# Storing each result tile in two transfers of 64 rows, from two queues

## The chip, the cores and the metric

The kernel runs on the 8 cores of one Trainium2 chip. Each core computes 256 of the 2048 output rows. The metric is the device time of the slowest core in microseconds (us). Before the change it is 61.11 us, the median of 3 runs (60.88 to 61.35).

## The reference

The reference is one layer of a graph attention network followed by a quantised feed-forward block, on `x` of 4 graphs x 512 rows x 512 columns:

```python
x = x + gat(ctx, adjacency=layernorm(x))           # two GAT layers, 8 heads of 64
x = x + bitlinear(silu(bitlinear(layernorm(x), W1)), W2)
# bitlinear: activations rounded to 8 bits per row, weights to -1, 0, 1 by their mean
```

A core's output is 256 rows x 512 fp32, that is 512 KB, in HBM.

## The kernel before

A core's 256 rows are two tiles of 128 rows (`OT = 2`), one row on each of the 128 partitions of the on-chip buffer. `one_neighbour` computes the layer for inputs in which each row has one dominating neighbour. Five engine programs, written out by hand and joined by semaphores, do the work: attention first, then the weights' rounding (`w1q`, `w2q`), the first matrix product and SiLU into `hidden`, its rounding and transposing, and last the second product, `project` (L764), in PSUM. SP starts nearly all loads and then has nothing more to do until the result.

The end is short. `result(t)` on DVE (L1105) scales the PSUM sum of tile t, adds the residual, writes `res[:, t, :]` (128 partitions x 512 fp32, 256 KB) and raises `outr[t]`. ACT waits for `outr[0]` and starts the store of tile 0 (L955). SP waits for `outr[1]` and starts the store of tile 1 (L577). Each store raises its own semaphore, `stored[t]`, by 16 when it has landed.

Beside that, POOL computes a verdict: whether the one-neighbour form is allowed for this input. All five engines wait for `verdict_ready`, read the verdict with a register load (L1214) and branch (L1224) past the general code (`general_attention`, `feed_forward`) that would otherwise run. Here every engine jumps. SP alone then waits for both `stored` semaphores (L1225), and this wait is the last instruction of the program in the trace. In the traces, queue q10 carries what ACT starts, q1 what SP starts; q8 and q14 carry instructions that the engines fetch ("instruction" in the table of queues).

Of the kernel before, what the change touches and what calls it, by code (L numbers as in the profile page):

```python
# [15 lines left out]
P = 128  # L16
# [5 lines left out]
OT = OWN // P  # L22
# [387 lines left out]
def one_neighbour(nc, A, wq, wdeq, ident, ident16, verdict, verdict_ready, stored, sb, pb, sem):  # L410
# [50 lines left out]
    res = sb("result", [P, OT, D], FP32)  # L461
# [27 lines left out]
    out_v = A["out"].rearrange("(t p) d -> p t d", p=P)  # L489
# [23 lines left out]
    def each(name, n=OT):  # L513
        return [sem(f"s_{name}{i}") for i in range(n)]
# [20 lines left out]
    f2, outr = (each(n) for n in ("f2_", "outr"))  # L535
# [22 lines left out]
    def sync_program(sp):  # L558
        def load(i, n):
            at, width = FF_LOADS[n]  # L560
            stretch = A[("ff1", "ff2")[i]][P * at:P * (at + width)].rearrange("(p c) -> p c", p=P)
            sp.dma_start(raw[i][:, at:at + width], stretch).then_inc(ff_in[i][n], 16)

        for t in range(RT):
            sp.dma_start(X[:, t, :], A["x"][t * P:(t + 1) * P]).then_inc(x_in[t], 16)  # L565
        sp.dma_start(ctxp[:], A["ctxp"]).then_inc(ctx_in, 16)
        sp.dma_start(w0[:], A["w0"]).then_inc(w0_in, 16)
        for n in range(1):
            load(0, n)
        for c in range(KD):  # L570
            sp.dma_start(w1[:, c], A["w1"][c]).then_inc(w1_in[c], 16)  # L571
        for n in range(1, len(FF_LOADS)):
            load(0, n)
        for n in range(len(FF_LOADS)):
            load(1, n)
        sp.wait_ge(outr[1], 1)
        sp.dma_start(out_v[:, 1, :], res[:, 1, :]).then_inc(stored[1], 16)  # L577

    def gpsimd_program(pool):
        link = Chain(pool, pchain)  # L580
# [248 lines left out]
    def scalar_program(act):  # L829
# [20 lines left out]
        def round_piece(i, j):  # L850
            assert j in ROUND[i]["act"]
            act.wait_ge(scaled[i], 1)
            nc.scalar.activation(piece(wqi, i, j), piece(raw, i, j), ACT.Copy,  # L853
                                 scale=wscale[:, i:i + 1]).then_inc(rounded[i]["act"], 1)
# [96 lines left out]
        round_piece(1, 2)  # L951
        copy_hT(1, 0)
        round_piece(1, 0)
        act.wait_ge(outr[0], 1)
        act.dma_start(out_v[:, 0, :], res[:, 0, :]).then_inc(stored[0], 16)  # L955

    def vector_program(dve):
        link = Chain(dve, chain)
# [227 lines left out]
        result(1)  # L1186

    sync_program(nc.sync)
    gpsimd_program(nc.gpsimd)
    tensor_program(nc.tensor)  # L1190
    scalar_program(nc.scalar)
    vector_program(nc.vector)


def attention_and_feed_forward(nc, A):
    with ExitStack() as ctx:
        def scope(c):
            return (lambda n, s, d: c.enter_context(nc.sbuf_tensor(n, s, d)),
                    lambda n, s, d: c.enter_context(nc.psum_tensor(n, s, d)),
                    lambda n: c.enter_context(nc.semaphore(n)))  # L1200
        sb, pb, sem = scope(ctx)
        ident = sb("ident", [P, P], FP32)
        ident16 = sb("ident16", [P, P], FP16)
        verdict = sb("verdict", [1, 1], mybir.dt.int32)
        wq = [sb("w1q", [P, KD * FF], BF16), sb("w2q", [P, KF * D], BF16)]
        wdeq = sb("w_dequant", [P, 2], FP32)
        verdict_ready = sem("verdict_ready")
        stored = [sem(f"stored{i}") for i in range(OT)]
        with ExitStack() as c:
            one_neighbour(nc, A, wq, wdeq, ident, ident16, verdict, verdict_ready, stored, *scope(c))  # L1210

        for eng in (nc.sync, nc.gpsimd, nc.tensor, nc.scalar, nc.vector):
            eng.wait_ge(verdict_ready, 1)
        proved = nc.values_load(verdict[0:1, 0:1], min_val=0, max_val=1)  # L1214
        with nc.If(proved == 0):
            nc.sync.wait_ge(stored[0], 16)
            nc.sync.wait_ge(stored[1], 16)
            nc.all_engine_barrier()
            x2 = sb("x2", [P, OT, D], FP32)
            with ExitStack() as c:  # L1220
                general_attention(nc, A, x2, ident, *scope(c))
            with ExitStack() as c:
                feed_forward(nc, A, x2, wq, wdeq, ident16, *scope(c))
        nc.sync.wait_ge(stored[0], 16)  # L1224
        nc.sync.wait_ge(stored[1], 16)  # L1225


# [54 lines left out]
```

## Time and profile before

| | |
|---|---|
| median of 3 runs | 61.11 us (60.88 to 61.35) |
| the profiled execution, its own time | 60.55 us |
| its span, slowest core (core 3) | 59.2 us |
| spans of the other cores | 57.8 to 58.3 us |
| busy shares on core 3 | PE 79%, DVE 71%, ACT 67%, POOL 52% |
| stores of tile 0 and tile 1, from issue to landing | 3.4 and 3.6 us |

The span goes from the first to the last instruction of a core. The profiled execution's time is 1.35 us longer than the span of its slowest core; what lies around the span is not in the trace of that core's own instructions. "DMA" is the mean busy share of the core's 16 DMA engines, and GB/s what they moved. A share of a queue is the time that its packets took, as a part of what 16 engines have in the stretch: in a stretch of 0.1 us, 100% are 1.6 us of one engine's time, so that a single packet of 1.4 us that starts there shows as 90%.

### The profile page before, as it was taken

The numbers are of one execution on the slowest core, as the hardware profiler recorded it, in microseconds if no ns is written. First come the engines' busy times: TensorE is split into PE (matmuls) and PEld (weight loads), VectorE is DVE, ScalarE is ACT, GpSimd is POOL, SyncE is SP. The second block draws the span as 40 slices with busy tenths as digits, with TensorE's granted clock in tenths as the row PEclk, the third lists the DMA queues.
The fourth block names the chain that finished last, engine by engine and source line by source line (L and its number), as shares of the span: only waits on it lengthen the run. The fifth ranks groups of instructions, "written<-read, shape, count | busy, mean of one in ns | idle before, by whom it ended". The sixth has DMA issues, their size and how long they took to land.

```text
span 59.2 us, 765 instructions; the slowest of 8 cores (57.8 to 59.2 us)
## 1 busy us (share of the span) xinstructions
PE 46.9 (79%) x212; PEld 22.1 (37%) x212; DVE 42.0 (71%) x88; ACT 39.7 (67%) x66; POOL 31.0 (52%) x53
## 2 busy tenths in 40 slices
PE   0999999797589999915984999999576999999000
PEld 0332637457244433303411534443352664342000
DVE  3244291811999999999999479978999999935500
ACT  1809044632999599699999927999999999600000
POOL 4730039999987887000898894000598009882000
PEclk9999999999999999999755559999999999999999
DMA  0899898999999999999999998500000000000451
GB/s 0 209 190 199 222 249 327 334 326 274 341 296 319 324 382 334 357 306 330 332 363 338 313 319 277 212 10 0 0 0 0 0 0 0 0 0 0 170 180 37
DMA packets 4330, 11.64 MB, mean 197 GB/s; under 512 B 481, under 2 KB 481, under 8 KB 4322
## 3 DMA queue, kind: packets, MB, share of 16 engines
q1 hardware_dynamic: 4176, 11.28, 61.3%
q10 hardware_dynamic: 146, 0.26, 1.3%
q8 instruction: 3, 0.05, 0.4%
q14 instruction: 5, 0.04, 0.3%
HBM read 11.02 MB, written 0.52 MB: 195 GB/s over the span
## 4 chain that ended last, share of the span: by engine, by line
DVE 26%; PE 22%; DMA 19%; SPq 11%; ACT 7%; POOL 6%; issue 3%; DVEq 0%; ACTq 0%
DMA ff_raw<-in_ff 19%; PE bank_pair L764 12%; DVE w_sums L979 9%; PE bank_pair L749 6%; SPq L571 4%; POOL h_rounded L644 4%; ACT hidden L892 4%; SPq L565 4%; ACT w2q L847 4%; PE bank_pair L756 3%; DVE x_after_attention L1013 2%; DVE x_absmax L1026 2%; DVE h_block_max L1072 2%; DVE gat_out L1007 2%; POOL w2q L637 2%
## 5 line engine op out<-in xcount | busy, mean ns | idle before, releaser
L672 PE MATMUL bank_pair<-clock_fill 128*128 128x512 bf16 x40 | 12.9, 459 | 1.4 <-DVE clock_fill L1120 1.4
L749 PE MATMUL bank_pair<-w1q,xqT 128*128 128x512 bf16 x32 | 9.2, 443 | 1.0 <-DVE w1q L1068 1.0
L979 DVE TENSOR_REDUCE w_sums<-ff_raw 128x1 f32<-128x1024 f32 (+1 forms) x7 | 7.9, 1136 | 0.1
L712 PE MATMUL bank_pair<-w,hT 128*128 128x512 f32 x16 | 7.1, 597 | 0.9 <-DVE hT L1001 0.9
L637 POOL TENSOR_SCALAR w1q<-ff_raw,w_scale 128x1024 int16<-128x1024 f32 x4 | 5.0, 1258 | 4.7 <-DVE w_scale L1057 4.7
L764 PE MATMUL bank_pair<-w2q,hqT 128*128 128x512 bf16 x32 | 7.4, 379 | 0.1
L672 PEld LDWEIGHTS bank_pair<-clock_fill 128*128 128x128 bf16 x40 | 4.3, 113 | 6.9 <-issue 3.6
L586 POOL TENSOR_TENSOR hidden<-hidden 128x1024 f32<-128x1024 f32 (+8 forms) x9 | 6.1, 679 | 0.7
L592 POOL TENSOR_TENSOR hidden<-x_graph 128x2048 f32<-128x2048 f32 x1 | 3.6, 3600 | 4.9 <-DMA x_graph<-in_x 4.9
L749 PEld LDWEIGHTS bank_pair<-w1q,xqT 128*128 128x128 bf16 x32 | 3.4, 111 | 6.2 <-issue 3.7
L853 ACT ACTIVATE w2q<-ff_raw,w_scale 128x1024 int16<-128x1024 f32 x5 | 5.7, 1154 | 0.0
L836 ACT ACTIVATE other_than_largest<-x_graph,top 128x512 bf16<-128x512 f32 x4 | 2.8, 718 | 4.2 <-DVE top L963 4.2
L963 DVE MAX8 top<-x_graph 128x8 f32<-128x512 f32 x4 | 2.7, 688 | 3.9 <-DMA x_graph<-in_x 3.9
L644 POOL TENSOR_SCALAR h_rounded<-hidden,h_absmax 128x1024 f16<-128x1024 f32 x2 | 2.2, 1118 | 6.0 <-DVE h_absmax L1079 6.0
L847 ACT ACTIVATE w2q<-ff_raw 128x1024 bf16<-128x1024 f32 (+1 forms) x6 | 5.4, 902 | 0.0
L892 ACT ACTIVATE hidden<-bank_pair,x_dequant 128x1024 f32<-128x1024 f32 x4 | 4.3, 1107 | 1.6 <-PE bank_pair L749 1.6
L1072 DVE TENSOR_REDUCE h_block_max<-hidden 128x1 f32<-128x1024 f32 x4 | 4.8, 1216 | 0.7 <-ACT hidden L892 0.7
L847 ACT ACTIVATE w1q<-ff_raw 128x1024 bf16<-128x1024 f32 (+1 forms) x5 | 4.8, 963 | 0.4 <-DMA ff_raw<-in_ff 0.4
L712 PEld LDWEIGHTS bank_pair<-w,hT 128*128 128x128 f32 x16 | 2.9, 189 | 4.6 <-issue 4.5
L764 PEld LDWEIGHTS bank_pair<-w2q,hqT 128*128 128x128 bf16 x32 | 2.9, 97 | 3.8 <-issue 0.5
L756 PE MATMUL bank_pair<-ident,h_rounded 128*128 128x128 f16 x32 | 2.4, 220 | 1.6 <-POOL h_rounded L644 1.6
L831 ACT ACT_TABLE_LOAD x2 | 2.6, 1283 | 1.3 <-PEq L1269 1.3
(104 smaller groups left out, 83.2 us busy)
## 6 DMA issues: line engine op xcount, KB each, us to landing
ff_raw<-in_ff SPq DMA_DIRECT2D x14, 512.0 KB, 14.7
w<-in_w SPq DMA_DIRECT2D x5, 256.0 KB, 8.8
x_graph<-in_x SPq DMA_DIRECT2D x4, 256.0 KB, 4.2
ff_raw<-in_ff SPq DMA_DIRECT2D x4, 256.0 KB, 15.6
ctx<-in_ctxp SPq DMA_DIRECT2D x1, 266.0 KB, 7.1
out<-result ACTq DMA_DIRECT2D x1, 256.0 KB, 3.4
out<-result SPq DMA_DIRECT2D x1, 256.0 KB, 3.6
b<-in_b ACTq DMA_DIRECT2D x1, 2.0 KB
```

The source lines that it names most:

```text
L586: link(nc.gpsimd.tensor_tensor(rows[:, :, 0:width], rows[:, :, 0:width], rows[:, :, width:2 * width], ALU.add))
L637: nc.gpsimd.tensor_scalar(piece(wqi, i, j), piece(raw, i, j), wscale[:, i:i + 1], 0.0, ALU.mult, ALU.add).then_inc(rounded[i]["pool"], 1)
L644: nc.gpsimd.tensor_scalar(h16[:, t, h], hid[:, t, h], ham[:, t, 2:3], ROUND16, ALU.mult, ALU.add).then_inc(hq[t][half], 1)
L672: nc.tensor.matmul(unused, fill[:, 0:P], fill[:], start=True, stop=True)
L712: last = nc.tensor.matmul(ps_g[t], hT[:, c * OWN + t * P:c * OWN + (t + 1) * P], w1[:, c, :], start=False, stop=(c == KD - 1))
L749: last = nc.tensor.matmul(ps_1[t][f], xqT[:, t, kc, :], w1q[:, f, kc, :], start=(kc == 0), stop=(kc == KD - 1))
L764: last = nc.tensor.matmul(ps_out[t], hqT[:, t, kc, :], w2q[:, kc, :], start=(kc == PROJECT[t][0] * per), stop=(kc == (PROJECT[t][-1] + 1) ...
L847: nc.scalar.activation(halves(wq, i, first, count), halves(raw, i, first, count), ACT.Abs, accum_out=wsums[:, i, n:n + 1]).then_inc(summed ...
L853: nc.scalar.activation(piece(wqi, i, j), piece(raw, i, j), ACT.Copy, scale=wscale[:, i:i + 1]).then_inc(rounded[i]["act"], 1)
L892: nc.scalar.activation(hid[:, t, 2 * pair * D:2 * (pair + 1) * D], src[:], ACT.Silu, scale=xdq[:, t:t + 1]).then_inc(silu[t], 1)
L979: nc.vector.tensor_reduce(wsums[:, i, n:n + 1], halves(raw, i, first, count), AX.X, ALU.add, apply_absolute_value=True).then_inc(summed[i] ...
L1072: nc.vector.tensor_reduce(hmx[:, t, pair:pair + 1], hid[:, t, 2 * pair * D:2 * (pair + 1) * D], AX.X, ALU.max, apply_absolute_value=True). ...
```

## The change

Both queues now store half of each tile. SP waits for `outr[0]` and stores partitions 0 to 63 of tile 0, then waits for `outr[1]` and stores partitions 0 to 63 of tile 1. ACT does the same with partitions 64 to 127. `stored[t]` is raised by both halves, so SP's last wait is for 32 instead of 16. The bytes are the same.

```diff
 def sync_program(sp):
...
-        sp.wait_ge(outr[1], 1)
-        sp.dma_start(out_v[:, 1, :], res[:, 1, :]).then_inc(stored[1], 16)
+        for t in range(OT):
+            sp.wait_ge(outr[t], 1)
+            sp.dma_start(out_v[0:P // 2, t, :], res[0:P // 2, t, :]).then_inc(stored[t], 16)
...
 def scalar_program(act):
...
-        act.wait_ge(outr[0], 1)
-        act.dma_start(out_v[:, 0, :], res[:, 0, :]).then_inc(stored[0], 16)
+        for t in range(OT):
+            act.wait_ge(outr[t], 1)
+            act.dma_start(out_v[P // 2:P, t, :], res[P // 2:P, t, :]).then_inc(stored[t], 16)
...
-        nc.sync.wait_ge(stored[0], 16)
-        nc.sync.wait_ge(stored[1], 16)
+        nc.sync.wait_ge(stored[0], 32)
+        nc.sync.wait_ge(stored[1], 32)
```

ACT's program at its end, before. `hqT` is the transposed hidden tile that the second product reads, `w2q` the rounded weights, `s_outr0` and `s_outr1` the semaphores of the two results:

```order
L898 ACTIVATE hqT<-bank_pair 128x1024 [waits s_hTt1_0]
L853 ACTIVATE w2q<-ff_raw,w_scale 128x1024 [waits s_scaled1]
L955 DMA out<-result 128x512 [waits s_outr0]
L1214 TENSOR_LOAD verdict [waits verdict_ready]
L1224 COMPARE_AND_BRANCH
```

And now:

```order
L899 ACTIVATE hqT<-bank_pair 128x1024 [waits s_hTt1_0]
L854 ACTIVATE w2q<-ff_raw,w_scale 128x1024 [waits s_scaled1]
L957 DMA out<-result 64x512 [waits s_outr0]
L957 DMA out<-result 64x512 [waits s_outr1]
L1216 TENSOR_LOAD verdict [waits verdict_ready]
L1226 COMPARE_AND_BRANCH
```

ACT's load of the verdict and its branch now stand behind the wait for the second result.

SP's program at its end, as a difference:

```order
 L562 DMA ff_raw<-in_ff 128x1024 x7
 L562 DMA ff_raw<-in_ff 128x512 x2
-L577 DMA out<-result 128x512 [waits s_outr1]
-L1214 TENSOR_LOAD verdict [waits verdict_ready]
-L1214 ISA x2
-L1224 COMPARE_AND_BRANCH
+L578 DMA out<-result 64x512 [waits s_outr0]
+L578 DMA out<-result 64x512 [waits s_outr1]
+L1216 TENSOR_LOAD verdict [waits verdict_ready]
+L1216 ISA x2
```

SP has one store more, ahead of the one that it had; what follows keeps its place behind the second result.

## Rows read from the trace of the kernel before

**Rows 1.** The page: span, and what the DMA engines moved in 40 slices.

```profile
span 59.2 us, 765 instructions; the slowest of 8 cores (57.8 to 59.2 us)
...
GB/s 0 209 190 199 222 249 327 334 326 274 341 296 319 324 382 334 357 306 330 332 363 338 313 319 277 212 10 0 0 0 0 0 0 0 0 0 0 170 180 37
```

**Rows 2.** Spans and granted clock of three cores.

```profile
core 0: 58.3 us, clock 0.989
...
core 3: 59.2 us, clock 0.942
...
core 5: 58.3 us, clock 0.995
```

**Rows 3.** The chain of waits, its last pieces: start, length, what.

```profile
51.85 2.77 PE bank_pair L764 x12
...
54.72 0.75 DVE result L1105
```

**Rows 4.** SP's own waits, 53 us to the end: total, times, longest.

```profile
SPq L1225 <- DMA out<-result: 2.4, 1, 2.4
```

**Rows 5.** The timeline from 50 us: start, length, engine, line, operation.

```profile
53.85 1.61 DVE L1105 SCALAR_TENSOR_TENSOR result<-bank_pair,h_absmax,x_after_attention 128x512 f32<-128x512 f32 x2 [1.55 <-PE bank_pair L764]
54.63 0.38 ACTq L955 DMA_DIRECT2D out<-result  x1
55.49 0.35 SPq L577 DMA_DIRECT2D out<-result  x1
```

**Rows 6.** The page's DMA issues: KB, us from issue to landing.

```profile
out<-result ACTq DMA_DIRECT2D x1, 256.0 KB, 3.4
out<-result SPq DMA_DIRECT2D x1, 256.0 KB, 3.6
```

**Rows 7.** DMA engines of core 3 by stretch, engines' columns first, then clock, share, GB/s.

```profile
55.25:55.50 0.25, 0.00 (x0) 0.00 (x0) 0.22 (x1) 0.00 (x0) 0.00 (x0) 1.00 0.04 16
55.50:55.75 0.25, 0.00 (x0) 0.00 (x0) 0.00 (x0) 0.00 (x0) 0.00 (x0) 1.00 0.78 311
55.75:56.00 0.25, 0.00 (x0) 0.00 (x0) 0.00 (x0) 0.00 (x0) 0.00 (x0) 1.00 0.94 369
...
56.75:57.00 0.25, 0.00 (x0) 0.00 (x0) 0.00 (x0) 0.00 (x0) 0.00 (x0) 1.00 1.15 344
57.00:57.25 0.25, 0.00 (x0) 0.00 (x0) 0.00 (x0) 0.00 (x0) 0.00 (x0) 1.00 0.26 82
...
57.75:58.00 0.25, 0.00 (x0) 0.00 (x0) 0.00 (x0) 0.00 (x0) 0.00 (x0) 1.00 0.15 57
...
58.25:58.50 0.25, 0.00 (x0) 0.00 (x0) 0.00 (x0) 0.00 (x0) 0.00 (x0) 1.00 0.06 25
58.50:58.75 0.25, 0.00 (x0) 0.00 (x0) 0.00 (x0) 0.00 (x0) 0.00 (x0) 1.00 0.06 25
```

**Rows 8.** Packets by queue, core 3, 55.4 to 56.3 us: packets, MB, share.

```profile
q10 hardware_dynamic: 131, 0.25, 70.9%
```

**Rows 9.** Fetched instructions, core 3, stretches of 0.1 us from 56.35 and 56.75.

```profile
q14 instruction: 1, 0.01, 47.2%
...
q14 instruction: 1, 0.01, 84.7%
```

**Rows 10.** Fetched instructions, core 3, 55.05 to 55.10, and 28.0 to 28.2 us.

```profile
q8 instruction: 1, 0.02, 180.6%
...
q14 instruction: 1, 0.01, 9.7%
```

**Rows 11.** Branches past the general code, and ACT's verdict load: duration, start.

```profile
L1214 ACTq TENSOR_LOAD <-verdict x1: 472/472/472, 55.1 to 55.1; - x1
...
L1224 POOLq COMPARE_BRANCH  x1: 45/45/45, 54.1 to 54.1; - x1
L1224 PEldq COMPARE_BRANCH  x1: 3854/3854/3854, 54.1 to 54.1; - x1
L1224 DVEq COMPARE_BRANCH  x1: 76/76/76, 55.3 to 55.3; - x1
L1224 ACTq COMPARE_BRANCH  x1: 54/54/54, 55.6 to 55.6; - x1
```

**Rows 12.** DMA engines of core 0 by stretch, the last three with stored rows.

```profile
57.25:57.50 0.25, 0.00 (x0) 0.00 (x0) 0.00 (x0) 0.00 (x0) 0.00 (x0) 0.50 0.19 74
57.50:57.75 0.25, 0.00 (x0) 0.00 (x0) 0.00 (x0) 0.00 (x0) 0.00 (x0) 0.50 0.15 57
57.75:58.00 0.25, 0.00 (x0) 0.00 (x0) 0.00 (x0) 0.00 (x0) 0.00 (x0) 0.50 0.05 16
```

**Rows 13.** Packets by queue, core 5, 57.0 to 57.2 and 57.2 to 57.9 us.

```profile
q10 hardware_dynamic: 3, 0.00, 5.5%
...
q1 hardware_dynamic: 12, 0.02, 7.7%
```

More of the change, by code:

```diff
@@ L1223, in attention_and_feed_forward @@
                 feed_forward(nc, A, x2, wq, wdeq, ident16, *scope(c))
-        nc.sync.wait_ge(stored[0], 16)
-        nc.sync.wait_ge(stored[1], 16)
+        nc.sync.wait_ge(stored[0], 32)
+        nc.sync.wait_ge(stored[1], 32)
 def kernel(**inputs):
```

## The prediction

> **What bounds the kernel now.** I read the page first, then the spans of the cores, then the chain of waits backwards from the end, and then only the last five microseconds. The page [rows 1] shows that DMA is idle from about 40 us until the stores: nothing that the change touches lies before the results. The spans [rows 2] show core 3 as the last, by 0.9 us, so it gives this execution's time. Its chain ends in the last matrix products and the second `result`, from 54.72 to 55.47 [rows 3]. After that SP waits 2.4 us for a store to land [rows 4], up to 59.1. All the change can move lies between the first result, near 54.6, and the end.
>
> Where do these 4.5 us go? The two results take 1.61 us together; ACT starts tile 0's store at 54.63 and SP tile 1's at 55.49, each within 0.04 us of its result [rows 5]. They land 3.4 and 3.6 us later [rows 6], tile 1's at 59.1. The first rows move about 0.85 us after the issue: 16 GB/s in the quarter before 55.50, then 311 [rows 7]. In full flow the share is 0.94 at 369 GB/s [rows 7], so one transfer already occupies all 16 DMA engines, and one 2 KB row takes about 0.08 us of an engine: 131 packets at 70.9% of 16 x 0.9 us is 10.2 us, over 131 [rows 8]. A tile of 128 rows is 8 rows per engine, 0.65 us. That is how the bulk goes: tile 1's is over near 57.1, when the flow falls from 344 to 82 GB/s [rows 7].
>
> But the end comes 2 us later. From 57.25 on only two or three engines are still storing, and from 58.25 to 58.75 a single one, at 25 GB/s [rows 7]. What holds these up are fetched instructions. Every engine that jumps past the general code fetches its next instructions over a DMA engine that also carries rows of the stores. There are three such fetches. One of 16 KB starts near 55.08 and takes 1.44 us (180.6% of 0.8 us); two of 8 KB start near 56.4 and 56.8 and take 0.76 and 1.36 us (47.2% and 84.7% of 1.6 us), against 0.31 us for one of the same size at 28 us (9.7% of 3.2 us) [rows 9, 10]. Rows waiting on such an engine leave after the fetch. By order of their branches [rows 11] I give the first to POOL or PE (54.2 plus 0.9), the second to DVE (55.40 plus 1.0), the third to ACT (55.61 plus 1.2). The last one fits the end: 56.80 + 1.36 = 58.16, and 8 rows of 0.08 us make it 58.8; the 0.35 us that are left to 59.15 pass between the last row and SP's wakening.
>
> **The change part by part.** The halves: 128 rows become 2 x 64. Whether one queue or two starts them, all rows go to the same 16 engines, 4 + 4 per tile and engine instead of 8, the same 0.65 us, if a half is spread over the engines as a whole is. Cost between 0 and a doubling of each packet; I take 0.1 us, since the single measured packet is near 0.08 us under full flow [rows 8] and nothing in the trace shows 64-row transfers. The trace has no gain to offer here either: one transfer fills the engines.
>
> The two added issues: SP's 0.35 us for tile 0 lies in its wait for tile 1's result, which comes 0.86 us after tile 0's; ACT's second issue of 0.38 us runs beside SP's [rows 5]. They add nothing; without that cover each would put 0.35 us before tile 1's first row. The number of landing signals doubles, from 32 to 64 small packets; I count nothing, as they stand between rows on engines that have 0.65 us of work in a 0.86 us interval.
>
> The moved part is ACT's branch. Its second store waits for the second result, so it is issued at 55.49 instead of ACT being free at 55.02. Behind it are queued ACT's verdict load (0.47 us) and its branch, 0.60 us from issue to jump now; they end near 55.49 + 0.38 + 0.60 = 56.47 instead of 55.61. Nobody waits for ACT after that within the program. Its fetch moves with it, by 0.86 us, from 56.8 to about 57.6. Then the bulk of tile 1, over near 57.1, is past ACT's DMA engine, and the fetch holds up no rows.
>
> What that frees: on core 3 the single late share, 58.80 back to the next ones. Those are DVE's (56.4 + 0.76 = 57.15, with 8 rows and company, about 58.2) and the first fetch's (56.52 plus 16 rows, of which the first go slowly beside the bulk, about 58.2): the flow of 57 GB/s at 57.75 to 58.00 [rows 7] is these two. So 0.6 us at most. On core 0 three late shares end within one another's reach: 74, 57, 16 GB/s up to 57.9 [rows 12]; to remove one gives 0.05 us. On core 5 the last share is the first fetch's: at 57.0 to 57.2 it still sends tile 0's rows, three q10 packets with the landing signal, and then has tile 1's eight to go, among the 12 q1 packets that remain [rows 13]; removing ACT's gives nothing there. DVE's and the first fetch stay where they are, because their branches do not move. They are late next, on every core.
>
> The sum, on the profiled execution: 60.55 us, of which 59.2 is core 3's span. With its own 0.6 us it would be 59.95; with the 0 to 0.05 us of the two other cores, 60.5. That execution is 0.56 us below the median of the runs, and which core is slowest, and by which fetch, is not the same each time. I take a gain of 0.2 us, nearer to the two cores than to the one, less 0.1 us for the halves: 61.11 - 0.1 = **61.0 us**.
>
> **The rivals.** *Halves in each other's way (slower).* If a transfer of 64 partitions moves slower than half of one of 128, each row may take up to twice 0.08 us. A tile then takes up to 1.3 us instead of 0.65, the first tile is not out before the second begins, and the first fetch's engine has 16 rows behind 56.5 on core 3 at up to 0.16: 59.1 instead of 58.2, or 0.3 us past the end of now. ACT's fetch at 57.6 then falls into tile 1's stretch (55.47 + 0.85 + two tiles' rest, up to 58.1) and holds up to 4 rows there: 57.6 + 1.36 + 0.33 = 59.3, 0.5 us past. With the slow first rows added I price it at 0.3 to 0.7 us: 61.4 to 61.8, middle 61.55. It decides where tile 1's bulk lasts more than about 1.1 us. For it: the first fetch's rows do go slowly beside others. Against it: in whole tiles all 16 engines keep 0.08 us. The Trainium skill, *SBUF — State Buffer*, section "Can I just issue two DMAs to hit both halves?", speaks for it: rows 0 to 63 and rows 64 to 127 each reach only half of the buffer's DMA ports, and two such transfers, issued together, were only 6% faster than one. With that page's 27.2 GB/s per port, 8 ports and 256 KB my estimate is 1.2 us a tile instead of 0.65; no run here shows it yet.
>
> *The late share goes for good (faster).* If the slowest core is usually slowest because of ACT's fetch, as core 3 here, the whole 0.6 us come: 60.5. For it: the one core that is 0.9 us behind the rest has such a share. Against: cores 0 and 5 gain 0.05 and nothing.
>
> *Another fetch ends last (no change).* If the third fetch is DVE's and not ACT's, or DVE's becomes longer, the end stays: 61.1.
>
> **How the numbers follow.** Forecast 0.50, at 61.0 with its own range 60.8 to 61.3; halves in each other's way 0.22; late share gone 0.15; another fetch last 0.13. About 1% (0.61 us) is what a measurement of this kernel can tell from no change: below 60.50 or above 61.72. Half of the faster rival and a little of the forecast lie below, 0.10; two fifths of the slower one and a little spread lie above, 0.11; the rest, 0.79, is within. A range of 60.5 to 61.7 leaves out about 0.09 on each side.
>
> **What would show it.** In the profile of the changed kernel: four stores of 128 KB; ACT's branch about 0.86 us later relative to the second result; a third fetch starting after the bulk has gone, with at most two engines storing after it. Right also if the flow of tile 1's bulk is again near 340 to 370 GB/s and lasts 0.65 to 0.8 us. It is wrong in the halves' price if a stretch of full flow shows well under 300 GB/s with all engines busy or single rows of 0.15 us, and wrong on the fetches if the last share still follows ACT's. It would be wrong as a whole if the time from the second result to SP's wakening, 3.7 us on core 3 now, changed by more than 0.6 us on most cores.

## The result and the profile after

The changed kernel takes 63.03 us (62.77 to 63.23, 4 runs) against 61.09 us (60.88 to 61.35) of the kernel before: 1.0313 times, 95% interval 1.0257 to 1.0369. It is 1.9 us slower. 61.0 us were predicted, with 61.7 as the upper end. Ratios with an interval, here and below, leave out executions in a slower state that every kernel falls into at times (one die longer at a lower granted clock, or the whole over 1.5% above the fastest), while the medians take in all.

The spans of five cores, with the mean granted clock, to be held against [rows 2]:

```profile
core 0: 59.3 us, clock 0.988
...
core 3: 59.0 us, clock 0.988
...
core 5: 58.8 us, clock 0.985
core 6: 59.4 us, clock 0.993
core 7: 59.6 us, clock 0.966
```

The slowest span is 59.55 us, 0.4 more than before. The time of this execution is 63.1 us. So 3.55 us now lie behind the last instruction of the slowest core, where there were 1.4 (60.55 less 59.15). Most of the loss is in a stretch that the rows of instructions do not cover. The time less the slowest span is 1.3 to 1.6 us in all executions of the kernel before whose spans are on record, on this chip and those used below (median near 1.4), and 2.5 to 3.55 in the four of the change (median 3.2): 1.8 of the 1.9 us.

What is in that stretch? The one thing that the trace still shows there is fetched instructions. Packets by queue (packets, MB, share of 16 engines), first the kernel before, core 3, 59.4 to 60.2 us, then the change, core 7, 59.5 to 63 us and 62.1 to 62.15 us:

```profile
q14 instruction: 2, 0.02, 6.3%
```

```profile
q14 instruction: 2, 0.02, 1.5%
...
q14 instruction: 1, 0.01, 40.5%
```

Before, both fetches are over at 60.0, and core 3 has none after. In the change, the last one takes 0.32 us (40.5% of 16 x 0.05 us) and is over at 62.4; on core 6 the last ends at 62.63. The execution ends 0.47 us after that, and 0.51 us after the last one in the kernel before, if its time is counted from the core's first instruction, as here throughout. Who fetches so late? The trace names no engine for a fetch, so the branches have to tell. The branches past the general code on core 7 (duration in ns, start), which answer to [rows 11]:

```profile
L1226 DVEq COMPARE_BRANCH  x1: 76/76/76, 55.6 to 55.6; - x1
...
L1226 ACTq COMPARE_BRANCH  x1: 54/54/54, 57.8 to 57.8; - x1
L1226 SPq COMPARE_BRANCH  x1: 45/45/45, 58.4 to 58.4; - x1
```

ACT, whose branch came 0.14 us after the end of the second result before (median of the cores), now branches 1.94 us after it. The shift of 1.8 us is more than the 0.86 of the forecast. SP's branch has moved too, from 1.29 to 2.63 us; which of the two matters is asked below. The verdict load and the stores on core 7, from issue to issue end in ns (least, median, most):

```profile
L1216 ACTq TENSOR_LOAD <-verdict x1: 584/584/584, 57.2 to 57.2; - x1
```

```profile
L578 SPq DMA_DIRECT2D out<-result x2: 547/968/1388, 54.9 to 55.8; - x2
L957 ACTq DMA_DIRECT2D out<-result x2: 564/968/1372, 54.9 to 55.8; - x2
```

The first issue of each queue takes 0.55 us where one of 128 rows took 0.35 and 0.38 [rows 5]; the second takes 1.37 here, 0.8 to 1.4 on six cores, and 0.5 on the two others. The verdict load takes 0.58 us here, and up to 0.96 on the other cores, instead of 0.47.

Then the rows themselves. The same columns as [rows 7], core 7:

```profile
56.25:56.50 0.25, 0.00 (x0) 0.00 (x0) 0.00 (x0) 0.00 (x0) 0.00 (x0) 1.00 1.09 197
56.50:56.75 0.25, 0.00 (x0) 0.00 (x0) 0.00 (x0) 0.00 (x0) 0.00 (x0) 1.00 0.70 131
56.75:57.00 0.25, 0.00 (x0) 0.00 (x0) 0.00 (x0) 0.00 (x0) 0.00 (x0) 1.00 0.95 271
...
58.00:58.25 0.25, 0.00 (x0) 0.00 (x0) 0.00 (x0) 0.00 (x0) 0.00 (x0) 1.00 1.05 197
```

All DMA engines are busy and move 197 GB/s, where they moved 369. Packets by queue, 56.2 to 56.7 us and 56.85 to 57.05 us:

```profile
q1 hardware_dynamic: 39, 0.08, 87.0%
...
q10 hardware_dynamic: 30, 0.06, 78.8%
```

39 rows in 87.0% of 8 us are 0.178 us a row, over twice the 0.078 of before [rows 8]. The other queue's half, rows 64 to 127, which moves by itself afterwards, goes at 0.084 us. From its first row to its last a tile takes 1.15 to 1.7 us on the eight cores; whole tiles with no fetch beside them take 0.82 to 0.92 us (in the program without jumps, below). And on six of the eight cores the flow of tile 1 now ends at once, without the trail of single engines of [rows 7]; on cores 1 and 5 a single engine still stores at 25 GB/s for up to 0.5 us. From the end of the second result to the end of the span, the store stretch below, the median core takes 3.62 us, against 3.36.

### The profile page after: what moved, and what is told of

Same layout as the page of the kernel before. It is cut to its first block, busy times and chain, and to the rows that moved or that the text cites. A ratio compares the mean times of both kernels' runs of the same rounds, so it can differ in the third digit from the quotient of the medians.

```text
span 59.4 us, 763 instructions; the slowest of 8 cores (58.7 to 59.6 us)
## 1 busy us (share of the span) xinstructions
PE 44.6 (75%) x208; PEld 22.2 (37%) x212; DVE 42.2 (71%) x88; ACT 40.1 (68%) x66; POOL 31.0 (52%) x53
## 3 DMA queue, kind: packets, MB, share of 16 engines
q1 hardware_dynamic: 4192, 11.28, 62.4%
## 4 chain that ended last, share of the span: by engine, by line
DMA 27%; POOL 18%; SPq 16%; PE 16%; DVE 9%; issue 4%; ACT 2%; DVEq 0%; ACTq 0%
DMA ff_raw<-in_ff 27%; PE bank_pair L765 12%; POOL w1q L638 8%; SPq L562 7%; SPq L571 5%; POOL h_rounded L645 4%; SPq L565 3%; PE bank_pair L757 3%; POOL x_rstd L633 2%; DVE h_block_max L1074 2%; ACT hidden L893 2%; POOL w2q L638 2%; POOL x_var_eps L632 2%; PE bank_pair L750 2%; DVE result L1107 1%
## 5 line engine op out<-in xcount | busy, mean ns | idle before, releaser
L673 PE MATMUL bank_pair<-clock_fill 128*128 128x512 bf16 x38 | 12.1, 452 | 1.4 <-DVE clock_fill L1122 1.4
L750 PE MATMUL bank_pair<-w1q,xqT 128*128 128x512 bf16 x31 | 7.3, 379 | 2.9 <-DVE w1q L1070 2.9
L750 PEld LDWEIGHTS bank_pair<-w1q,xqT 128*128 128x128 bf16 x32 | 2.9, 97 | 6.9 <-issue 3.8
L869 ACT ACTIVATE elu_exp_first<-bank_pair,ctx 128x256 f32<-128x256 f32 x4 | 1.7, 470 | 3.4 <-PE bank_pair L708 3.4
```

The costliest lines, as they stand in the source:

```text
L673: nc.tensor.matmul(unused, fill[:, 0:P], fill[:], start=True, stop=True)
L750: last = nc.tensor.matmul(ps_1[t][f], xqT[:, t, kc, :], w1q[:, f, kc, :], start=(kc == 0), stop=(kc == KD - 1))
```

## The experiments

The theory after the result: **ACT's late jump** lengthens the run, since the program is over only when every engine has fetched and run what stands behind its branch. The rivals: **SP's later jump** does it; **two queues** at once make issues and rows slow; **64 rows** as such do; **rows on half of the ports** do. "Beyond the span" is the time less the span of the slowest core, a median over the executions of a kernel. The chips used here granted most cores about 0.87 of the full clock, so that a time is compared with that of the kernel before on the same chip, in the same series, and the change's own time beyond the span is less there (2.3 and 1.6 us), as one core's span stands out more.

What decides is gathered here: ACT's branch and the store stretch, both from the end of the second result, medians of the cores of one profile, and the time beyond the span, in us.

| kernel | ACT's branch | store stretch | beyond the span | ratio |
|---|---|---|---|---|
| before | +0.14 | 3.36 | 1.4 | 1 |
| the change | +1.94 | 3.62 | 3.2 | 1.031 |
| ACT waits for the second result | +0.67 | 3.30 | 1.84 | 1.005 |
| halves by columns | +1.03 | 3.50 | 2.14 | 1.011 |
| ACT waits for its landing (two series) | +1.70, +2.34 | 3.10, 3.29 | 2.66, 2.70 | 1.017, 1.017 |
| SP stores both tiles whole (two series) | -2.72, -2.02 | 3.22, 3.53 | 1.32, 1.42 | -, 1.007 |
| SP starts all four halves | -2.72 | 4.78 | 1.32 | 1.022 |
| each its own halves | +1.00 | 4.67 | 1.47 | - |
| ACT only in tile 0 | +0.77 | 4.57 | 1.34 | 1.031 |

Two columns move apart: where ACT branches late, the time beyond the span grows and the store stretch stays; where one engine issues halves in sequence, the stretch grows and the time beyond the span stays. In the last two rows ACT branches nearly as late as with halves by columns, but the store stretch is 1.1 us longer, and the span ends last.

The fetches fit ACT. Queue q14 carries four of 8 KB to each core near the end. Wherever ACT's branch is moved to, one starts 0.7 to 1.7 us behind it and another 3.2 to 4.7 us. In the eleven programs in which ACT branches after the second result, the last of the four is over 3.6 to 5.1 us after ACT's branch, but 2.3 to 5.8 us after SP's. And SP's branch moves without a cost behind the span: it comes 2.62 us after the second result where SP starts all four halves, and 2.40 where ACT stores only in tile 0, about as late as in the change (2.63), yet only 1.3 us lie beyond the span. Where ACT waits for its landing SP's branch stays at 1.29, and 2.7 us stand there.

**SP starts all four halves.** ACT issues no store and jumps early.

```
 sp.wait_ge(outr[t], 1)               # t = 0, then 1
 sp.dma_start(out_v[0:P // 2, t, :], ...)
+sp.dma_start(out_v[P // 2:P, t, :], ...)
-act.wait_ge(outr[0], 1)
-act.dma_start(out_v[:, 0, :], ...)
```

> SP alone starts all four transfers of 64 rows, ACT none. Three theories. ACT theory (the run ends with what ACT still has to do after its late jump): ACT jumps early, so the time beyond the span falls from 3.5 us back to about 1.4 us and the run takes 61.0 to 61.8 us. Rows theory (a transfer of 64 rows sends its rows slowly): a row still takes 0.12 to 0.14 us instead of 0.085, the stores land late, the spans stay at 58.7 to 59.6 us, and if this is the whole loss the run stays at 63. Issue theory (two queues that issue together slow each other): each issue takes 0.35 us as before the change, not 0.55 to 1.4.

Measured: 63.32 against 62.29 us, ratio 1.0215 (1.0027 to 1.0402); beyond the span 1.32 us. SP's issues and its branch on core 0 (ns, start):

```profile
L577 SPq DMA_DIRECT2D out<-result x1: 546/546/546, 55.0 to 55.0; - x1
L578 SPq DMA_DIRECT2D out<-result x1: 582/582/582, 55.6 to 55.6; - x1
L580 SPq DMA_DIRECT2D out<-result x1: 595/595/595, 56.2 to 56.2; - x1
L581 SPq DMA_DIRECT2D out<-result x1: 603/603/603, 56.8 to 56.8; - x1
...
L1226 SPq COMPARE_BRANCH  x1: 45/45/45, 58.7 to 58.7; - x1
```

With no second queue, a 64-row issue still takes 0.55 to 0.60 us, and rows take 0.137 us in the mean. So two queues are not what makes either slow. What follows: the halves cost something by themselves, here through the span, as the last issue starts 0.8 us after the end of the second result (56.0 on this core); and with ACT's jump early, nothing is added behind the span.

**ACT waits for the second result, stores as before.**

```
 act.dma_start(out_v[:, 0, :], res[:, 0, :]).then_inc(stored[0], 16)
+act.wait_ge(outr[1], 1)
```

> The kernel before, but ACT waits for the second result after its whole-tile store, so that its verdict load and jump come about 0.86 us later; the stores themselves are unchanged. ACT theory: 61.4 to 62.0 us, with the added time beyond the span and ACT's second fetch about 0.3 to 0.9 us later. Rows theory and issue theory: 61.1 us, no change.

Measured: 62.43 against 62.29, ratio 1.0047 (0.9987 to 1.0106); beyond the span 1.84. The jump came only 0.5 us later (0.67 us after the second result instead of 0.14). That is too small a step to tell from nothing in the time, though the stretch behind the span grew.

**Halves by columns**: both queues as in the change, but 128 rows of 1 KB each.

```
-sp.dma_start(out_v[:, 1, :], res[:, 1, :])
+sp.dma_start(out_v[:, t, 0:D // 2], res[:, t, 0:D // 2])     # t = 0, then 1
+act.dma_start(out_v[:, t, D // 2:D], res[:, t, D // 2:D])    # t = 0, then 1
```

> Both queues store half of each tile as in the change, but the halves are 128 rows by 256 columns (1 KB rows) instead of 64 rows by 512. Rows theory: all 16 engines go undisturbed, rows of 1 KB take about half of 0.085 us, the spans fall back to 57.8 to 59.2 us. Issue theory: the four issues still take 0.55 us and more. ACT theory: the time beyond the span stays above 2 us where ACT's jump is late, so 61.8 to 63; if only the 64 rows matter, 61.1.

Measured: 62.88 against 62.29, ratio 1.0108 (1.0056 to 1.0161); beyond the span 2.14. Issues on core 0:

```profile
L577 SPq DMA_DIRECT2D out<-result x1: 348/348/348, 55.4 to 55.4; - x1
L957 ACTq DMA_DIRECT2D out<-result x1: 388/388/388, 55.4 to 55.4; - x1
L579 SPq DMA_DIRECT2D out<-result x1: 344/344/344, 56.5 to 56.5; - x1
L959 ACTq DMA_DIRECT2D out<-result x1: 374/374/374, 56.5 to 56.5; - x1
```

Two queues at the same time issue in the usual time, and rows of 1 KB take 0.046 us, as half of 2 KB should. The rival of two queues falls a second time. What is left of the change here is ACT's jump, 1.03 us after the second result: 0.6 us slower, with the store stretch at 3.50 us.

**SP stores both whole tiles, ACT nothing**, in two series.

```
+sp.wait_ge(outr[0], 1)
+sp.dma_start(out_v[:, 0, :], res[:, 0, :]).then_inc(stored[0], 16)
-act.wait_ge(outr[0], 1)
-act.dma_start(out_v[:, 0, :], res[:, 0, :]).then_inc(stored[0], 16)
```

> SP stores both tiles whole, ACT stores nothing and jumps as soon as the verdict is there. Rows and issue theories: 61.1 us as before. ACT theory: ACT's share after the span ends more than 1 us earlier; no slower than 61.1, and down to 60.6 if ACT alone set the end of the kernel before.

> SP stores both tiles whole and ACT none, once more with more rounds. ACT theory: ACT's chain no longer sets any part of the end, 0.3 to 0.7 us faster than before. Store theory: the same stores at the same moments, no change.

Measured: 61.80 against 62.29 (no interval), then 62.52 against 62.54, ratio 1.0069 (1.0016 to 1.0123); beyond the span 1.32 and 1.42. ACT's jump comes 2 to 2.7 us ahead of the second result's end, and that gains nothing. So the kernel before stood at the point where ACT just did not matter: earlier is worth nothing, later costs.

**Each queue stores its own tile in two halves**, in sequence, ACT tile 0 and SP tile 1.

```
-act.dma_start(out_v[:, 0, :], res[:, 0, :])
+act.dma_start(out_v[0:P // 2, 0, :], res[0:P // 2, 0, :])
+act.dma_start(out_v[P // 2:P, 0, :], res[P // 2:P, 0, :])
```

> Each queue keeps its own tile, as before, but stores it in two transfers of 64 rows, one behind the other. Rows theory: rows of 0.13 to 0.16 us and 0.55 us an issue, although no two queues work on one tile; the second half is issued 0.6 us later, tile 1 lands 0.8 to 1.2 us later, the spans grow by that, and ACT jumps about 0.8 us later: 0.7 to 1.2 us slower. If the slow rows come only from two queues working on one tile: rows of 0.085 us, issues of 0.35 us, 0.2 to 0.4 us slower.

Measured: 63.59 against 62.54 (no interval); beyond the span 1.47; issues 0.53 to 0.61 us; rows of tile 0 in 0.145 us, those of tile 1's first half mostly in 0.084. It agrees with the first experiment: halves in sequence cost about 1 us, all of it in the span.

**ACT waits until its store has landed.** The stores are those of before; ACT's jump alone moves.

```
 act.dma_start(out_v[:, 0, :], res[:, 0, :]).then_inc(stored[0], 16)
+act.wait_ge(stored[0], 16)
```

> The kernel before with its whole-tile stores; ACT only waits, behind its own store, until that store has landed, and then loads the verdict and jumps. Its branch then ends some 2.5 to 3 us after the second result, later than in the change, while the stores are those of before. ACT theory: 1.5 to 2.5 us slower than before, with spans as before. Store theory: no change, within 0.3 us.

> Whole-tile stores, ACT waits for its store's landing before its jump. If the end follows ACT: 1.0 to 1.5 us slower than before, over half of what the change loses, with stores that land as before. If the stores' landing sets the end: within 0.3 us of before.

Measured: 63.66 against 62.54, ratio 1.0173 (1.0059 to 1.0287); then 63.53 against 62.14, ratio 1.0172 (1.0068 to 1.0275). Beyond the span: 2.66 and 2.70. Branches on core 5 of the first, and the fetches there from 61 to 64 us:

```profile
L1225 DVEq COMPARE_BRANCH  x1: 76/76/76, 57.9 to 57.9; - x1
...
L1225 ACTq COMPARE_BRANCH  x1: 54/54/54, 59.7 to 59.7; - x1
```

```profile
q14 instruction: 2, 0.02, 1.8%
```

ACT's jump is 1.70 us behind the second result (median of the cores), and two fetches follow where this core's program, with its last instruction at 61.0, was already over. This is the experiment that decides: no store differs, no instruction of the program waits for ACT, SP branches when it did before, and the run is 1.7% longer.

**The change again**, in the series of the last two.

> The change itself once more, beside the next three kernels. 1.9 us slower than before, 3%. ACT theory: ACT's branch ends about 2 us after the second result (0.14 us before the change), and some 5 us pass from there to the end of the run, so that the end follows ACT and not SP's wait. Store theory (the loss is the later landing of the halves): the time moves by what the spans move, 0.4 to 0.9 us.

> The change, timed beside the next three on one chip. 1.9 us slower than before (3%).

Measured: 64.43 against 62.54 and 63.42 against 62.14 (both without interval). In the second series the change's 1.3 us stand beside 1.4 of ACT's wait alone; without an interval for the change, this says only that the two are of one size.

**Without the jumps**: the verdict's load, the branch and the general code are left out, so that the program runs straight to its end; once with the stores of before, once with those of the change. Both were run in two series.

```
-proved = nc.values_load(verdict[0:1, 0:1], min_val=0, max_val=1)
-with nc.If(proved == 0):
-    ...
```

> The kernel before without the verdict's load, the branch and the general code behind it (the fallback for other inputs is left out), so that no engine jumps. If fetches after the jumps hold up the last rows, none is left: the stores are over 0.65 us after their first row, tile 1 lands 2.2 to 2.5 us after its issue instead of 3.0 to 3.6, and the run is 1 to 2 us faster than before. If the landing is slow in itself: no change of the landing.

> The change without the verdict's load, the branch and the general code (fallback left out), to be compared with the kernel before in the same form. What is left of the change is the halves alone. If ACT's late jump is one part of the loss and the halves the other: 0.6 to 1.1 us slower than that kernel, instead of 1.9. Store theory (all of the loss is in the stores): 1.9 us slower. ACT theory alone (the halves cost nothing): equal within 0.3 us.

> The kernel before without load, branch and general code (fallback left out). As in its first run: 0 to 1% slower than before, since one 16 KB fetch per core is left beside the stores in most cores.

> The change without load, branch and general code (fallback left out). If the halves are the smaller part: 0.3 to 0.8 us slower than the kernel before in the same form. If they are the greater part: 1.2 us or more slower.

Measured: 62.48 and 62.73 us in the first series, beside 62.59 of the kernel before (ratios 1.0105, 1.0019 to 1.0192, and 1.0175, 1.0013 to 1.0337); 62.13 and 62.16 in the second, beside 62.14 (no intervals). Beyond the span: 1.33 and 1.28 with whole tiles, 1.55 and 1.47 with halves. Without jumps the change's stores cost little or nothing in the time, less than the 0.6 to 1.1 and 0.3 to 0.8 us that were expected. That the straight program would be faster than the kernel before, as expected at first, is not so: some cores still have one fetch of 16 KB, of 1.1 to 2 us, beside their stores.

But the cores without such a fetch show the halves' own price. The store stretch on core 0 at full clock, whole tiles first (second result over at 54.26), then halves (over at 54.88); the columns of [rows 7]:

```profile
54.50:54.75 0.25, 0.00 (x0) 0.00 (x0) 0.00 (x0) 0.00 (x0) 0.00 (x0) 1.00 1.00 393
...
55.50:55.75 0.25, 0.00 (x0) 0.00 (x0) 0.00 (x0) 0.00 (x0) 0.00 (x0) 1.00 0.92 369
55.75:56.00 0.25, 0.00 (x0) 0.00 (x0) 0.00 (x0) 0.00 (x0) 0.00 (x0) 1.00 0.44 164
56.00:56.25 0.25, 0.00 (x0) 0.00 (x0) 0.00 (x0) 0.00 (x0) 0.00 (x0) 1.00 0.00 0
```

```profile
55.25:55.50 0.25, 0.00 (x0) 0.00 (x0) 0.00 (x0) 0.00 (x0) 0.00 (x0) 1.00 0.82 188
55.50:55.75 0.25, 0.00 (x0) 0.00 (x0) 0.00 (x0) 0.00 (x0) 0.00 (x0) 1.00 0.89 164
...
56.75:57.00 0.25, 0.00 (x0) 0.00 (x0) 0.00 (x0) 0.00 (x0) 0.00 (x0) 1.00 1.01 336
57.00:57.25 0.25, 0.00 (x0) 0.00 (x0) 0.00 (x0) 0.00 (x0) 0.00 (x0) 1.00 0.53 164
```

In this second series, the store stretch without a fetch in it is 2.14 to 2.17 us on five cores with whole tiles, and 2.89 to 2.97 on eight with halves; in the first, 2.13 to 2.14 on three against 2.94 to 3.09 on six. Both times the halves cost 0.8 us or a little more. The time did not show it, because with whole tiles the slowest cores were those with a fetch beside their rows.

**Other rows**: SP stores rows 32 to 95 of each tile, ACT rows 0 to 31 and 96 to 127.

```
+sp.dma_start(out_v[32:96, t, :], res[32:96, t, :])     # t = 0, then 1
+act.dma_start(out_v[0:32, t, :], res[0:32, t, :])
+act.dma_start(out_v[96:P, t, :], res[96:P, t, :])
```

> SP stores rows 32 to 95 of each tile in one transfer, ACT rows 0 to 31 and rows 96 to 127 in two. If rows go slowly because rows 0 to 63 reach only half of the buffer's ports, rows 32 to 95 reach all of them: SP's rows take 0.085 us, and its issue perhaps 0.35 us, while ACT's rows stay slow. If any transfer of 64 rows is slow: SP's rows take 0.12 to 0.17 us and its issue 0.55 us as in the change. The run is slower than the change in both cases, by 0.3 to 1 us, for ACT has four issues.

Measured: 64.03 against 62.59, ratio 1.0385 (1.0285 to 1.0484); beyond the span 1.94, as ACT has four issues. SP's rows take 0.085 to 0.094 us, ACT's 0.110 to 0.129. So a transfer of 64 rows can go at full speed. That it does so because its rows come from the middle is not shown: SP's rows start behind ACT's rows 0 to 31 in fourteen of the sixteen tiles, and a half that goes second went at 0.084 us in the change too. SP's issue takes 0.51 and 0.62 us all the same on seven of eight cores, so an issue can be slow where the rows are fast. ACT's first transfer, of 32 rows, was issued in 0.35 us.

**ACT stores its half of tile 0 only**, SP the other three.

```
 sp.dma_start(out_v[0:P // 2, 1, :], ...)
+sp.dma_start(out_v[P // 2:P, 1, :], ...)
-act.wait_ge(outr[1], 1)
-act.dma_start(out_v[P // 2:P, 1, :], ...)
```

> The change, but ACT stores only its half of tile 0; SP stores both halves of tile 1. ACT jumps early again, before the second result is out. ACT theory: the time beyond the span falls back to 1.4 us, and the run is 0.8 to 1.3 us slower than before (SP's third issue and the slow rows) instead of 1.9. Store theory: tile 1 lands later still than in the change, 2.2 us or more slower.

Measured: 63.60 against 62.59, ratio 1.0305 (1.0188 to 1.0422); beyond the span 1.34, back to the value of before, while the store stretch, 4.57 us, is that of halves which one engine issues in sequence. ACT still jumps 0.77 us after the second result, as its verdict load takes 0.96 us:

```profile
L1217 ACTq TENSOR_LOAD <-verdict x1: 955/955/955, 57.4 to 57.4; - x1
```

So this kernel takes the cost behind the span away and puts one in the span in its place; by itself it does not tell which half of the change is the dearer.

## Why the prediction was wrong

**The step that failed: "Nobody waits for ACT after that within the program", and with it the 1.35 us behind the span, taken as a constant.** The sentence is true of the program's instructions, and the forecast took the stretch behind the span for a fixed addition. It is not one. In all fourteen profiles of programs with the jump, the time is the later of two ends: the slowest core's last instruction plus 1.30 to 1.45 us, or the last fetched instructions of any core plus 0.3 to 0.55 us. In the kernel before, both gave the same end: 59.15 + 1.40 and 60.04 + 0.51 are 60.55. (Of the straight programs this holds with whole tiles, 1.30 and 1.29 us; with halves 1.81 and 1.57 us follow the span. In the first of these three cores have a 16 KB fetch behind the span, and two of these end 0.20 and 0.24 us past the time as counted here; in the second none is there. So the two ends are read from these profiles, good to some 0.2 us, and why the run waits for them is not shown.) That two ends met before made the constant look safe, and no rival moved that end. From ACT's branch to the end of the run 4.9 us passed before, 5.1 in the change (core 6, the last to fetch), and 4.1 in the kernel where ACT waits for its landing (core 5), so whatever delays the branch delays the run once the stores no longer end last. The rows to ask were in the trace of before: fetches after the last instruction, with nothing in the program that needs them.

**The size of ACT's delay** was 0.86 us in the forecast: the wait for the second result. It became 1.8 (0.14 to 1.94 us after the result). The rest are the second issue at 0.5 to 1.4 us, priced 0.38, and the verdict load at 0.58 to 0.96 instead of 0.47.

**"They add nothing"** of the two issues took 0.35 and 0.38 us of 128-row transfers for those of 64 rows. These take 0.53 to 0.61 with one tile to a queue, and 0.46 to 1.39 in the change. SP's cover, the 0.86 us to the next result, does hold for its first. Nothing covers the second.

**The halves** were priced at 0.1 us; in the straight programs they measure 0.8. The rival "halves in each other's way" had the slow rows right (0.15 to 0.18 us for the half that goes first; a tile in 1.15 to 1.7 us, in the straight programs, with no fetch beside it, 1.0 to 1.3) and would have given 61.4 to 61.8, still short of 63.03. In the Trainium skill, *SBUF — State Buffer*, section "Can I just issue two DMAs to hit both halves?", two transfers of 64 rows gain little, since each reaches only its own ports and only one transfer over all 128 partitions reaches them all. The runs agree that nothing is gained, and that the half that goes first is slow, 0.178 us a row. They don't show the ports to be the reason: rows 64 to 127 of tile 0 lie on one half too and go at 0.084 us on all eight cores of the change, rows 0 to 63 of tile 1 mostly at 0.084 where each queue stores its own halves, and the middle rows' 0.085 to 0.094 were mostly those of a transfer that goes second. Where the slow rows come from stays open.

**The fetch that moves** past tile 1's bulk was right for the profile shown above. On cores 1 and 5 a short trail of one engine is left. "DVE's and the first fetch stay where they are" was wrong in its first half: the first 8 KB fetch starts 1.66 to 1.85 us behind DVE's branch, before 0.94 to 1.09, and takes 0.31 us on every core instead of 0.7 to 1.3. Why it moved is not known. The gain was larger than the 0.2 us taken: the store stretch grew by only 0.26 us (3.36 to 3.62) where the halves by themselves cost 0.8, so about 0.5 came back. This split is worked out, not measured by a run of its own, and the gain is not always there: in the two later profiles of the change, four of sixteen cores again have a fetch beside the last rows and a stretch of 4.5 to 4.9 us.

**The signs it named** caught the halves and missed the failure. Rows of 0.15 us and a flow under 300 GB/s with all engines busy are there. But its sign for being wrong as a whole, over 0.6 us more from the second result to SP's wakening, did not show: core 3's 3.68 us became 3.76, and no core's changed by more than 0.6. The two other rivals, the late share gone and another fetch last, both kept the end inside the span, and neither time came.

**The sum, put right:** 0.8 for the halves, less 0.5 for the fetch, and 1.8 behind the span give 2.1 us; measured were 1.9. In the profiled executions the results themselves came 0.8 us later on the median core, ahead of all that the change touches; on the slowest core it is 0.3. On full-clock cores of other profiles they lie between 54.2 and 55.3, whichever way the stores go, so I give the change no part of it; where it comes from was not tried.

**What stays open:** what ACT does in the 4 to 5 us from its branch to the end of the run, beyond the two fetches that are seen; why a 64-row issue takes longer than one of 128 rows or of 32 (neither a second queue nor the rows' place explains it); why the half that goes first sends its rows slowly; and why the second issue takes 0.8 to 1.4 us on ten of the change's twelve cores at full clock, but 0.46 to 0.50 on all twelve at the lower clock, where the second result comes 0.2 us later behind the first, and 0.47 to 0.58 on all sixteen without the jumps. No version was measurably faster than the kernel before.

## What to carry to other kernels

An engine that nobody waits for can still end the run: look at what each engine does behind its last instruction, and at the time from the last span to the end of the execution, before a wait is put ahead of a jump that leaves the program. Give the last wait to the engine that has to wait anyway, and let the others go. Here a store that already filled all DMA engines gained nothing from a second queue, and lost when the pieces were halves of the rows.

## What was not expected of the hardware

- Seven profiles of programs with the jump ended 0.3 to 0.55 us after the last fetch of instructions on any core, though all spans were over up to 3.1 us before that fetch was.
- Issuing a transfer of 64 rows took 0.53 to 0.61 us with one queue at work on a tile, one of 128 rows 0.34 to 0.39, with 2 KB a row or with 1 KB, and one of 32 rows 0.35.
- In the change, the half of tile 0 that went first sent its rows in 0.15 to 0.18 us each and the other in 0.084, on all eight cores; on four of them tile 1 did the same with the halves exchanged.
